# A graph layer with routed experts: wider feature packets, and expert tiles begun before routing ends

## The diff under test

Each of the 128 partitions takes 13 consecutive feature rows in one packet, so block k of a piece holds every 13th column, and the transposes read the adjacency rows in that order. A weight matrix is loaded, split by ScalarE and GpSimd and stored to HBM in each of chunks 2 to 17; a tile then loads its expert's two parts by DMA, with its norm scale and biases in eight more columns, in place of copies by VectorE; the scale and shift of the norm are applied to the turned rows. A first table, made in chunk 18 from the 16 chunks routed by then, gives 14 full tiles; these run directly after the last chunk, and the remaining routing of chunks 17 to 19 is woven into tiles 0 to 9 on each engine. A second table gives the other 33. The residual rows come back during tiles 3 to 8. The trailing steps keep one residual buffer instead of two.

```diff
-    FEAT_PARTS = [(0, 8), (8, 24), (24, 40), (40, 56), (56, 68), (68, KT)]
+    FEAT_PARTS = [(i * KP, (i + 1) * KP) for i in range(PIECES)]
...
+    EARLY = 14
+    KNOWN = LAST - 3
+    assert KNOWN * K * U - E * (U - 1) >= EARLY * U and EARLY % 2 == 0
...
+    split_dram = nc.dram_tensor("split_weights", [E, P, 2, 2 * H + 8], F32, kind="Internal").ap()
...
-                                  item_feat[g * GI + a * BLK:g * GI + b * BLK, :].rearrange("(k j) f -> j k f", j=BLK)
+                                  item_feat[g * GI + a * BLK:g * GI + b * BLK, :].rearrange("(j k) f -> j k f", j=BLK)
...
+        def splitting(k):
+
+            return k.there and (not k.fixed or FIRST_SPLIT <= k.c < FIRST_SPLIT + SPLITS)
+
...
+            def load_part(k):
+                after(sp, w_stored, 32 * (k.c - FIRST_SPLIT))
+                e = k.before - 1
+                if k.s == 0:
+                    sp.dma_start(w_raw[:], W1[e, :, :] if k.fixed else
+                                 W1[bass.ds(e, 1), :, :].rearrange("a d h -> (a d) h")).then_inc(w_loaded, 16)
+                else:
+                    sp.dma_start(w_raw[:].rearrange("p (c d) -> p c d", c=HC),
+                                 W2[e, :, :].rearrange("(c p) d -> p c d", p=P) if k.fixed else
+                                 W2[bass.ds(e, 1), :, :].rearrange("a (c p) d -> p (a c) d", p=P)).then_inc(w_loaded, 16)
+
+            def store_parts(k):
+                sp.wait_ge(w_rest_ready, k.c - FIRST_SPLIT + 1)
+                e = k.before - 1
+                for n, part in enumerate((w_high, w_rest)):
+                    at = slice(n * H, (n + 1) * H)
+                    sp.dma_start(split_dram[e, :, k.s, at] if k.fixed else
+                                 split_dram[bass.ds(e, 1), :, k.s, at].rearrange("a p h -> (a p) h"),
+                                 part[:].bitcast(F32)).then_inc(w_stored, 16)
+
...
+            def load_w(k, part, w, here):
+
+                e = sp.value_load(entry(early_e, tab_e, k), min_val=0, max_val=E - 1)
+                sp.dma_start(w[:, k.s, :].bitcast(F32), split_dram[bass.ds(e, 1), :, part, :].rearrange("a p n -> (a p) n")
+                             ).then_inc(here[k.s], 16)
+
+            def load_tile(k):
+
+                b = k.back(1)
+                if not k.fixed or k.c < NT:
+                    load_x(k)
+                    free(sp, gelu_ready, (k.c - 1) * HC)
+                    load_w(k, 0, w1s, w1_here)
+                if not k.fixed or b.c >= 0:
+                    free(sp, yT_ready, b.c - 1)
+                    load_w(b, 1, w2s, w2_here)
+                if k.fixed and k.c == 2:
+                    keep_x1(K19)
+                if k.fixed and k.c == EARLY - 2:
...
+            sp.wait_ge(early_ready, 1)
+            sp.wait_ge(adj_turned, CH * (2 * PIECES))
+            sp.wait_ge(w_stored, 32 * SPLITS)
+            sp.wait_ge(cols_stored, 32)
+            for k in (At(KNOWN - 1, 1, KNOWN // 2 - 1), At(KNOWN - 2, 0, KNOWN // 2 - 1)):
+                sp.wait_ge(scattered[k.s], scatters(k))
+            chunks(sp, load_tile, EARLY + 2, 1, NT)
...
+                    if i == 2 and k.there and splitting(k):
+                        act.wait_ge(w_loaded, 16 * (k.c - FIRST_SPLIT + 1))
+                        act.activation(w_high[:], w_raw[:], ACT.Copy).then_inc(w_high_ready, 1)
...
-                act.activation(x_hi[:, k.s, :], bank[4][:], ACT.Copy).then_inc(x_hi_ready, 1)
+                act.activation(x_hi[:, k.s, :], x_bank[:], ACT.Identity, bias=w1_cols[:, k.s, 1:2],
+                               scale=w1_cols[:, k.s, 0:1]).then_inc(x_hi_ready, 1)
...
+            def late_routing(n):
+
+                if n == 0:
+                    rstd(2, K19)
+                if n in (1, 2):
+                    if n == 1:
+                        dest_there(K18)
+                    dispatch(K18, K18.tiles()[2 * n - 2:2 * n])
+                if n == 3:
+                    second_weight(K19)
+                if 5 <= n < 5 + len(K19.tiles()):
+                    if n == 5:
+                        dest_there(K19)
+                    dispatch(K19, K19.tiles()[n - 5:n - 4])
+
+            chunks(pool, tile, EARLY, 0, NT)
 
...
+            def late_routing(n):
+
+                if n == 1:
+                    pe.wait_ge(g_ready, K19.c + 1)
+                    pe.wait_ge(logits_ready, K18.c + 1)
+                    turn_back(pe, route_turn, gT, K19).then_inc(g_turned, 1)
+                if n == 3:
+                    pe.wait_ge(x1_ready, K19.c + 1)
+                    ranks(K18, route_ranks)
+                if n == 5:
+                    pe.wait_ge(xn2_ready, K19.c + 1)
+                    pe.wait_ge(dest_ready, K18.c + 1)
+                    turn(pe, route_turn, xn2, K19).then_inc(xn2_turned, 1)
+                if n == 6:
+                    logits(K19)
+                if n == 8:
+                    pe.wait_ge(logits_ready, K19.c + 1)
+                    ranks(K19, route_ranks)
+
+            turn_in(At(0, 0, 0))
+            logits(K18)
...
-                                          nat[:, s, 0:b - a, :].rearrange("p r (k j) -> p r k j", j=BLK)
+                                          nat[:, s, 0:b - a, :].rearrange("p r (j k) -> p r k j", k=KP)
...
+            def early_table():
+
+                dve.wait_ge(pos_steps, KNOWN * 4)
+                counts()
+                table(dve.tensor_tensor(over_early, count[:].unsqueeze(2).to_broadcast([1, E, CH]),
...
+            def rows_full(k):
 
                 if k.fixed and k.c >= NT:
                     return
                 dve.wait_ge(x_hi_ready, k.c + 1)
-                dve.tensor_tensor(x_lo[:, k.s, :], bank[4][:], x_hi[:, k.s, :].bitcast(F32), ALU.subtract
...
+            def late_routing(n):
+
+                if n == 0:
+                    destinations(K17, ps_w)
+                    route_top(K18)
+                if n == 1:
+                    residual(K19, route_turn)
+                if n == 2:
+                    route_weights(K18)
+                if n == 3:
+                    second_norm(K19)
+                if n == 4:
+                    destinations(K18, route_ranks)
+                if n == 5:
+                    dispatch_rows(K19)
+                if n == 6:
+                    route_top(K19)
+                if n == 7:
+                    route_weights(K19)
+                if n == 8:
+                    destinations(K19, route_ranks)
+                if n == 9:
+                    late_table()
+
...
```

More of the change, by code:

```diff
@@ L276, in graph_moe_kernel @@
         cols_ready = sem("cols_ready")
+        cols_stored = sem("cols_stored")
+        early_ready = sem("early_ready")
+        w_loaded = sem("w_loaded")
+        w_high_ready = sem("w_high_ready")
+        w_rest_ready = sem("w_rest_ready")
+        w_stored = sem("w_stored")
+        w1_here = [sem(f"w1_here{s}") for s in range(2)]
+        w2_here = [sem(f"w2_here{s}") for s in range(2)]
+        x_full_ready = sem("x_full_ready")
         xs_loaded = [sem(f"xs_loaded{s}") for s in range(2)]
@@ L445, in scatters, with entry @@
             return (k.before * 4 + len(k.tiles())) * (K * 16)
+        def entry(early, late, k):
+            if k.fixed and k.c < EARLY:
+                return early[0:1, k.c:k.c + 1]
+            return late[0:1, k.c - EARLY:k.c - EARLY + 1] if k.fixed else late[0:1, bass.ds(k.c - EARLY, 1)]
+        def splitting(k):
+            return k.there and (not k.fixed or FIRST_SPLIT <= k.c < FIRST_SPLIT + SPLITS)
+        K17, K18, K19 = At(LAST - 2, 1, 8), At(LAST - 1, 0, 9), At(LAST, 1, 9)
+        assert LAST == 19 and FIRST_SPLIT + SPLITS == CH - 2
         def fill_up(eng, experts):
@@ L471, in _, with bring_x @@
             load_features(sp, range(NG), range(1, len(FEAT_PARTS)))
+            def bring_x(k):
+                after(sp, x1_ready, k.c - 1)
+                xr = k.rows(x)
+                move_rows(sp, k, lambda t, t0, m: xin[0:m, k.s, t, :], lambda t, t0, m: xr[t0:t0 + m, :],
+                          (xin[:, k.s, :, :], xr.rearrange("(t p) d -> p t d", p=P) if not k.last else None),
+                          x_loaded[k.s], 16)
+                after(sp, rem_turned, k.c)
+                sp.dma_start(rem_nat[:, 0:k.n // BLK, :],
+                             k.rows(adj)[:, REM0:N].rearrange("(r a) j -> a r j", a=BLK)
+                             ).then_inc(rem_loaded, 16)
@@ L473, in step @@
             def step(k):
-                k2 = k.back(2)
+                k1, k2 = k.back(1), k.back(2)
                 starting = k.fixed and k.c == 0
[L476 to L482, removed]
@@ L483, in step @@
-                for i in range(PIECES):
+                for i in range(PIECES):
+                    if i == 0 and k1.there and splitting(k1):
+                        store_parts(k1)
+                    if k.fixed and k.c == 2 and i == 0:
+                        sp.wait_ge(cols_ready, 1)
```

(202 more changed lines are left out.)

357 lines of the change are left out of this document (138 added, 219 removed).

## The program it belongs to

```python
h = item_feat @ W_item.T + b_item                   # 10000 x 128
b = layernorm(x) @ W_user.T + b_user
x = x + relu(adj @ h + b)                           # adj is 10000 x 10000, float32
xt = layernorm(x)
logits = xt @ Wr + br                               # 8 experts
top_p, top_idx = top_k(softmax(logits), 2)          # weights: top_p / sum
xe = layernorm(xt)[None] * ln_g[:, None] + ln_b[:, None]
hh = gelu(einsum('end,edh->enh', xe, W1) + b1)      # 128 -> 512
y  = einsum('enh,ehd->end', hh, W2) + b2            # 512 -> 128
x  = x + sum over the two picks of weight * y[pick]
```

## The kernel as it stood

| | |
|---|---|
| median of 3 runs | 1796.89 us (1796.77 to 1797.62) |
| profiled execution | 1791.84 us, span 1790.1 us |
| busy: PE, DVE, ACT, POOL | 1668.9, 1525.4, 598.5, 1233.3 us |
| adjacency transposes on DVE, line 994 | 238, of 3544 ns each |
| loads of a half piece, four of 416 KB | 7.6 to 7.8 us from issue to landing (median) |
| DMA in all | 479.90 MB, mean 268 GB/s |

### Its profile

One profiled execution on the slowest core, in us unless ns is written; L12 is line 12 of the kernel. 1 busy time (PEld: TensorE's weight loads), 2 busy tenths in 40 slices (PEclk: granted clock), 3 DMA queues, 4 the chain that ended last, 5 costly groups with the idle time before them and its releaser, 6 DMA issues.

```text
span 1790.1 us, 23828 instructions
## 1 busy us (share of the span) xinstructions
PE 1668.9 (93%) x6278; PEld 1059.1 (59%) x6278; DVE 1525.4 (85%) x2512; ACT 598.5 (33%) x549; POOL 1233.3 (69%) x1115
## 2 busy tenths in 40 slices
PE   5899999999999999999999999999997599999960
PEld 5555555555555555555555555555565478888850
DVE  2778898998998998998998998998988678888855
ACT  2322222222222222222222222222222288888850
POOL 0476568678678678678778768768777447787870
PEclk9999999999999999999999999999998599999995
DMA  9999999999999999999999999999976732222218
GB/s 211 298 316 325 324 314 318 325 316 326 327 304 335 318 322 329 330 310 330 328 317 325 328 317 324 332 315 316 337 224 198 181 89 83 81 83 80 83 58 349
DMA packets 346818, 479.90 MB, mean 268 GB/s; under 512 B 34233, under 2 KB 337937, under 8 KB 346001
## 3 DMA queue, kind: packets, MB, share of 16 engines
q1 hardware_dynamic: 204816, 250.33, 47.6%
q10 hardware_dynamic: 130880, 206.22, 35.1%
q0 software_dynamic: 11072, 22.76, 3.8%
HBM read 443.84 MB, written 35.37 MB: 268 GB/s over the span
## 4 chain that ended last, share of the span: by engine, by line
PE 63%; DVE 15%; issue 7%; POOL 7%; DMA 4%; SPq 3%; DVEq 0%; ACT 0%; POOLq 0%; ACTq 0%
PE bank L824 31%; DVE adjT L994 8%; PE bank L928 6%; PE bank L916 6%; PE bank L837 5%; PE bank L832 5%; PE bank L834 5%; POOL y_slots L776 2%; DVE xn L982 2%; POOL adj_rest L705 2%; PE bank L419 2%; SPq L410 2%; DMA y_far<-y_slots 2%; POOL expert_regions L714 2%; PE bank L425 1%
## 5 line engine op out<-in xcount | busy, mean ns | idle before, releaser
L994 DVE STREAM_TRANSPOSE adjT<-nat 128x3328 f32<-128x3328 f32 x238 | 834.3, 3544 | 87.4 <-PE bank L837 87.4
L705 POOL TENSOR_TENSOR adj_rest<-adjT,adj_high 128x512 fp32r<-128x512 f32 (+1 forms) x600 | 733.2, 1254 | 212.1 <-ACT adj_high L599 212.1
L824 PE MATMUL bank<-adjT,h_rows 128*128 128x512 f32 (+1 forms) x1920 | 832.2, 586 | 3.5 <-DVE h_rows L965 3.0
L824 PEld LDWEIGHTS bank<-adjT,h_rows 128*128 128x128 f32 x1920 | 359.5, 190 | 417.2 <-issue 402.6
L599 ACT ACTIVATE adj_high<-adjT 128x2560 fp32r<-128x2560 f32 (+1 forms) x120 | 274.9, 2291 | 799.9 <-PE bank L837 799.7
L776 POOL DMA_INDIRECT y_slots<-spare,place_now x188 | 236.0, 1255 | 100.8 <-issue 60.7
L832 PE MATMUL bank<-adj_high,h_high 128*128 128x512 f32 (+1 forms) x600 | 278.3, 464 | 0.0
L837 PE MATMUL bank<-adj_rest,h_high 128*128 128x512 f32 (+1 forms) x600 | 235.1, 392 | 4.8 <-POOL adj_rest L705 3.4
L834 PE MATMUL bank<-adj_high,h_rest 128*128 128x512 f32 (+1 forms) x600 | 231.4, 386 | 0.0
L714 POOL DMA_INDIRECT expert_regions<-rows,dest x158 | 159.0, 1006 | 41.3 <-issue 40.7
L832 PEld LDWEIGHTS bank<-adj_high,h_high 128*128 128x128 f32 x600 | 112.9, 188 | 46.6 <-issue 27.7
(11 more groups left out here) (151 smaller groups left out, 1470.2 us busy)
## 6 DMA issues: line engine op xcount, KB each, us to landing
nat<-in_adj ACTq DMA_DIRECT2D x468, 416.0 KB, 7.8
nat<-in_adj SPq DMA_DIRECT2D x468, 416.0 KB, 7.6
spare<-expert_regions SPq DMA_DIRECT2D x47, 260.0 KB, 2.9
y_near<-y_slots SPq DMA_DIRECT2D x3, 1792.0 KB, 10.4
xin<-in_x SPq DMA_DIRECT2D x19, 256.0 KB, 9.0
x_kept<-x SPq DMA_DIRECT2D x19, 256.0 KB, 10.0
h_rows<-in_L_gnn_item_feat SPq DMA_DIRECT2D x12, 256.0 KB, 8.7
y_slots<-spare,place_now POOLq DMA_INDIRECT x188
```

Of the source, the lines that this page charges most:

```text
L705: pool.tensor_tensor(adj_rest[:, i % TS, WHOLE + j, 0:k.n], adjT[:, i % TS, WHOLE + j, 0:k.n], adj_high[:, j, 0:k.n].bitcast(F32), ALU.sub ...
L824: pe.matmul(acc[k.s][:, 0:k.n], h_rows[:, i * KP + j, :], adjT[:, i % TS, j, 0:k.n], start=(i == 0 and j == 0), stop=False)
L994: dve.transpose(adjT[:, i % TS, :, a * BLK:b * BLK].rearrange("p k (r a) -> p r k a", a=BLK), nat[:, s, 0:b - a, :].rearrange("p r (k j) - ...
```

## Forecast, written ahead of the run

Three stretches were taken to decide the time: start, chunks (TensorE busy 299.80 of 300 us) and hand-over to the expert tiles. The sum was 1796.9 - 18 + 3 - 35 = 1747 us, range 1725 to 1785 us.

## Timing with the edit

New time over old: 1.1945, so slower.

The changed kernel takes 2145.85 us (median of 4 runs, 2140.79 to 2146.99) against 1796.83 us before: ratio 1.1945, 95% interval 1.1914 to 1.1975. That is 349 us slower, where 50 us faster was forecast. The profiled execution's span is 2144.5 us.

What follows compares the result with a forecast made beforehand.

Steps and rivals of the forecast that it cites:

- The sum: Whole kernel: 1796.9 us less 18 at the start, plus 3 in the chunks, less 35 behind the last chunk, 1747 us.
- the strongest way to the other side: Chunk transposes reading every 13th element take twice 3.544 us, giving a time near 2500 us; chance one in seven.
- Start: Before the steady pieces: 13-row packets shorten feature DMA issue, x is asked for sooner, 12 MB take some 38 us; 18 saved.
- Chunks: In the chunks: TensorE already full, weight splitting adds 0.77 MB to some 21.6 MB each, mostly hidden; about 3 us lost.
- Hand-over: From last chunk to expert tiles: 14 early tiles fill a 52 us gap, 17 us left for routing; 35 us gained.
- virtual 52 us: Kernel before: tile 0's start, reckoned back from tiles every 6.4 us, lies at 1426.5 us, 52 us after the last chunk's matmuls.
- 17 us for the routing: Behind the last chunk: time left for VectorE and GpSimd to finish the routing beside the early tiles, 17 of 52 us.

## Review

### Why the prediction was wrong

**The main cause.** The changed kernel is 349 us slower because its transposes read every 13th float32 of the adjacency rows. Each of the 238 takes 5921 ns on average in place of 3544 ns, 566 us in all; VectorE, busy 92% in the chunks before, is full (98%), and TensorE waits 175.6 us for it. With the column order alone put into the kernel before, it took 2191.64 us and the transposes 5914 ns; with consecutive columns read and all else of the change kept, they were back at 3544 ns and the time fell from 2145.85 to 1881.24 us. The 566 us did not all come out in the time: a chunk's twelve transposes take 29 us longer, but VectorE's other work in a chunk fell from 18.8 to 11.6 us and its idle time by some 3 us. That leaves about 18 us a chunk, or the 357 us by which the last chunk ends later.

**The step that failed.** The sum left the transposes at their old time: it held nothing for the strided read. The prediction named such a read as the strongest way to the other side, but gave it one chance in seven, because no row showed one; and it doubled the transposes and came to 2500 us, where the factor is 1.67. That no row shows an access is no reason to price it low: a row that carries 834 us of an engine with 8% of slack deserved to be forecast by what a new access does to it. What costs is the distance between neighbours. With steps of 1, 2, 4, 8, 13 and 52 float32 the same instruction took 3604, 3620, 6283, 6393, 6044 and 7040 ns. The Trainium skill, page SBUF — State Buffer, section Door 1: The DMA port swizzle, says that SBUF has lines of 16 bytes and that at least two accesses must hit a line for full rate. By that rule 8 bytes are free and 16 pay, and the traces agree. That page of the Trainium skill gives no size. In these runs the strided reads take 1.67 to 1.95 times as long.

**Start, 18 us forecast, 2.5 us had.** The sum took 12 MB at the 327 GB/s of the chunks. Feature packets of 13 rows are issued by 17 us and not by 38 us. But in the first 40 us of a run with consecutive reads the DMA engines were full (share 1.00) and moved only 227 GB/s; the first adjacency halves were there at 42.2 us, VectorE stood 12.4 us for them in the midst of the features, and the pieces' even rhythm of 10.28 us began at 72.38 us, before at 74.90 us.

**Chunks, 3 us of loss forecast.** The bytes were rightly judged, the order of the queue was not looked at. The change has SyncE wait for the split weights and send them, with the residual, ahead of a chunk's first loads. With consecutive reads this order cost about 81 us: the kernel took 1.046 times the kernel before as the change has it (1881.24 us), and 1.001 times with the two stores and the wait for them put behind x (1795.82 us), at the same bytes. In the first VectorE waited 119.7 us of 1000 for x, in the second 2.3 us, and x landed 18.0 and 9.3 us after its issue; SyncE stood 85.6 us of 1000 for GpSimd to finish the split in the first and not at all in the second. Asking for x sooner was no way out in the one execution of it that was traced, among its longer ones (1861.23 us): there VectorE waited 112.4 us of 1000 for the adjacency rows. In the changed kernel itself no wait of VectorE for x is left between 500 and 1500 us: this loss is hidden behind the slow transposes, so the two losses don't add up. With the stores behind x the chunks end 4.2 us later than before (1378.4 against 1374.2 us) after a start 2.5 us sooner: 6.7 us for the splitting and what else is new in the chunks, by one trace of each.

**Hand-over, 35 us forecast, 2.7 us had.** The stage behind the last chunk takes 413.2 us, before 415.9 us. Tile 0 does start 3 us behind the last chunk in place of the virtual 52 us. But the 14 tiles were priced at their steady 6.4 us, with 17 us for the routing, and this is the step that failed here. In the changed kernel TensorE was busy 99.9 of the 130.7 us from the end of the last chunk, at a mean granted clock of 0.83, and the last tile's matmuls end 357.2 us behind the last chunk, before 358.9 us. In the run with the stores behind x, where the chunks run as before, the products of tile 0 end 20 us behind the last chunk (before 65 us), those of tile 11 already 131 us (before 135 us). Its trace shows three things in between. TensorE idled 30.6 of 131.4 us: 15.7 us for tiles' rows, 10.5 of them at the end, where the load of the rows queues behind nine fills of the regions, and 14.0 us for what VectorE hands it. GpSimd was taken up without a break for 84.6 us by 54 indirect transfers, 1.57 us for each with issue and waits, 14 of them routing rows that the tiles' own scatters must wait behind; before that it stood 14.4 us for its first destinations. And about 30 of TensorE's 100.8 busy us fell into stretches that begin in its waits or right behind them, where the granted clock was 0.50 (1.2 GHz): the twelve matmuls that take 2.80 us at 2.4 GHz took 5.49 us there, so by an estimate from these two some 15 us were lost to the clock. That is read from the trace alone. No run took the routing off GpSimd or moved the fills, so what each of the three is worth by itself is not shown.

**The sum.** Without the strided read and with the stores behind x the kernel takes 1795.82 us, the same as before (1.001): of 18 + 35 us of gains 2.5 and about 2 came, and the splitting took them. So the forecast of 1747 us would have missed without the strided read too.

### What to carry to other kernels

When a layout change buys longer DMA packets, look at which engine then reads with a step, and how full it is: here a step of 16 bytes or more between float32 neighbours made VectorE's transposes 1.67 to 1.95 times as long, while 8 bytes were free. In a queue that issues in order, a wait and a store ahead of the loads of a loop delay all of them; put behind the loads that are needed first, the same bytes were free within 7 us. Work moved into a gap is priced on every engine and queue that the gap's own work holds, here GpSimd's indirect transfers and SyncE's fills, and not on the engine that idled alone.

### What had not been expected of the hardware

The step in cost lies between 8 bytes (3620 ns) and 16 bytes (6283 ns); from there the time is nearly flat up to 52 bytes (6044 ns) and higher again at 208 bytes (7040 ns). The extra time of the changed kernel goes by the element, whatever the size: 1050 ns against 701 ns for the first transposes of 512 elements (0.68 ns more for each element), 885 against 568 ns for the six of 416 (0.76 ns), and 6048 against 3608 ns (medians of all 238) for those of 3328 (0.73 ns). And DMA engines with a share of 1.00 moved 227 GB/s in the first 40 us and 334 GB/s at a share of 1.03 in the chunks of the same run, so a full share alone doesn't tell the rate; why, no run here shows.
